# Expert weights: gate and up split once ahead and kept as halves, down streamed per tile

**Trace summary.** How to read it: one execution, slowest core, us unless ns; L and a number is a source line. 1 busy time by engine, 2 the same in 40 slices (tenths; PEclk the granted TensorE clock), 3 DMA queues, 4 the chain that set the end, 5 groups by cost and what they waited for, 6 DMA issues and landing times.

```text
span 1191.1 us, 24236 instructions
## 1 busy us (share of the span) xinstructions
PE 1128.1 (95%) x7883; PEld 954.6 (80%) x7883; DVE 884.1 (74%) x2014; ACT 812.5 (68%) x2283; POOL 728.9 (61%) x784
## 2 busy tenths in 40 slices
PE   8899999999989999999998899987999999998996
PEld 7788888888877888888877677777878888887875
DVE  5888888889863667666676688876778788945795
ACT  6888787878833655555555488883477888645884
POOL 4799889989750224234263677662268777753665
PEclk9999999999999999999999899998999999999999
DMA  7001000000102000000020124521343332321001
GB/s 285 1 19 32 19 32 18 13 18 18 19 1 71 1 2 1 1 2 1 2 89 19 63 81 133 237 76 36 91 99 47 52 54 46 54 45 63 1 20 53
DMA packets 40381, 57.06 MB, mean 48 GB/s; under 512 B 8432, under 2 KB 35056, under 8 KB 38608
## 3 DMA queue, kind: packets, MB, share of 16 engines
q1 hardware_dynamic: 31536, 45.43, 11.4%
q0 software_dynamic: 8736, 10.25, 5.4%
HBM read 43.93 MB, written 11.74 MB: 47 GB/s over the span
## 4 chain that ended last, share of the span: by engine, by line
PE 42%; issue 8%; ACT 7%; DVE 6%; POOL 5%; DMA 2%; POOLq 0%; ACTq 0%; DVEq 0%
PE bank L44 6%; PE bank L46 6%; PE bank L45 6%; PE bank L1811 5%; ACT x_prob L1401 4%; PE bank L847 2%; PE bank L875 2%; PE bank L858 2%; PE bank L1495 2%; PE bank L1511 1%; PE bank L154 1%; PE bank L1441 1%; PE bank L1803 1%; PE bank L2330 1%; POOL a_prob L1019 1%
## 5 line engine op out<-in xcount | busy, mean ns | idle before, releaser
L911 ACT ACTIVATE a_prob<-a_prob,a_neg_max 128x128 f32<-128x128 f32 x256 | 99.7, 391 | 116.6 <-DVE a_neg_max L957 116.6
L510 DVE SCALAR_TENSOR_TENSOR ssm_conv<-bank,conv_w,ssm_conv 128x508 f32<-128x508 f32 (+2 forms) x240 | 160.6, 732 | 13.3 <-ACT ssm_conv L400 13.3
L1019 POOL TENSOR_TENSOR a_prob<-a_prob,a_inv 128x512 f32<-128x512 f32 x64 | 66.6, 1041 | 138.8 <-DVE a_inv L962 138.8
L2029 DVE TENSOR_TENSOR e_w_lo<-expert_raw,e_w_hi 128x512 fp32r<-128x512 f32 x156 | 100.4, 685 | 23.9 <-ACT e_w_hi L1904 20.0
L674 POOL TENSOR_TENSOR ssm_u_lo<-ssm_conv,ssm_u_hi 128x512 fp32r<-128x512 f32 x80 | 101.5, 1293 | 23.7 <-ACT ssm_conv L410 23.7
L44 PE MATMUL bank<-w_out_hi,ssm_u_hi 128*128 128x256 f32 x320 | 92.5, 289 | 3.4 <-POOL ssm_u_lo L674 3.4
L1401 ACT ACTIVATE x_prob<-bank,x_neg_max 128x128 f32<-128x128 f32 x256 | 89.7, 401 | 6.7 <-DVE x_neg_max L1378 6.7
L1904 ACT ACTIVATE e_w_hi<-expert_raw 128x512 fp32r x156 | 89.1, 624 | 7.5 <-issue 5.2
L1283 POOL TENSOR_TENSOR x_prob<-x_prob,x_inv 128x512 f32<-128x512 f32 x64 | 66.9, 1052 | 40.4 <-DVE x_inv L1382 39.9
L46 PE MATMUL bank<-w_out_hi,ssm_u_lo 128*128 128x256 f32 x320 | 90.3, 282 | 0.0
L45 PE MATMUL bank<-w_out_lo,ssm_u_hi 128*128 128x256 f32 x320 | 90.0, 281 | 0.0
(11 more groups left out here) (370 smaller groups left out, 3613.1 us busy)
## 6 DMA issues: line engine op xcount, KB each, us to landing
expert_raw<-in_experts_laid SPq DMA_DIRECT2D x8, 1536.0 KB, 7.8
attn_raw<-in_attn_w_laid SPq DMA_DIRECT2D x1, 4096.0 KB, 17.9
w_in_raw<-in_L_attn_in_proj_w SPq DMA_DIRECT2D x5, 640.0 KB, 5.6
w_out_raw<-in_L_attn_out_proj_w SPq DMA_DIRECT2D x5, 512.0 KB, 3.9
x_res<-in_x SPq DMA_DIRECT2D x4, 512.0 KB, 5.5
x_res<-in_x SPq DMA_DIRECT2D x1, 2048.0 KB, 8.6
x_context<-in_ctx_t_laid SPq DMA_DIRECT2D x8, 256.0 KB, 3.7
z_rows<-x_kept_next_z SPq DMA_DIRECT2D x8, 256.0 KB, 2.3
```

Of the source, the lines that this page charges most:

```text
L510: op = dve.scalar_tensor_tensor(out=acc, in0=xs, scalar=conv_w[:, c, TAPS - 1 - back:TAPS - back], in1=acc, op0=ALU.mult, op1=ALU.add)
L911: e = act.activation(prob[:, m % 4, i, :], prob[:, m % 4, i, :], ACT.Exp, bias=neg_max[:, m % 4, i:i + 1], accum_out=total[:, m % 4, i:i + 1])
L1019: pool.tensor_tensor(prob[:, t % 4, :, :], prob[:, t % 4, :, :], inv[:, t % 4, :].unsqueeze(2).broadcast_to([P, 4, P]), ALU.mult).then_inc ...
L2029: dve.tensor_tensor(w_lo[:, i, k, :], W[:, bass.ds(at + ((GATE_AT, UP_AT)[i] + k * FFN), FFN)], w_hi[:, i, k, :].bitcast(F32), ALU.subtrac ...
```

**Timings so far.**

| what | value |
|---|---|
| median of the runs | 1193.34 us |
| the profiled execution, its span | 1191.1 us |
| TensorE busy over the span | 1128.1 us (95%) |
| VectorE, ScalarE, GpSimd busy | 884.1, 812.5, 728.9 us |
| self-attention | about 376 to 658 us |
| cross-attention | about 658 to 820 us |
| routing | about 820 to 852 us |
| expert tiles | about 852 to 1066 us |
| second layer | about 1070 to 1191 us |
| the weight split in the expert loop: high halves on ScalarE | 156 x 624 ns |
| the weight split in the expert loop: low halves on VectorE | 156 x 685 ns |
| DMA, hardware queue | 45.43 MB, 11.4% of 16 engines' span |

**Computes.**

```python
x = x + _L0_attn_ref(_layernorm(x), ...)          # five SSM layers, then 16-head causal self-attention
x = x + _L0_xattn_ref(_layernorm(x), ctx, ctx, ...)  # cross-attention, 16 heads
x = x + _L0_ffn_ref(_layernorm(x), router, gating, up, down)
x = x + _L1_attn_ref(_layernorm(x), Wq, Wk, Wv)
x = x + _L1_xattn_ref(_layernorm(x), ctx, ctx, ...)  # layer norms of the context inside
x = x + _L1_ffn_ref(_layernorm(x), rhs)           # int8 product

def _L0_ffn_ref(x, router_kernel_DE, kernel_gating_EDF, kernel_up_EDF, kernel_down_EFD):
    # D = 256, F = 512, E = 8 experts, each token goes to the 2 best
    logits_BSE = jnp.einsum('BSD,DE->BSE', x, router_kernel_DE)
    probs_BSE = jax.nn.softmax(logits_BSE, axis=-1)
    weights_BSK, indices_BSK = jax.lax.top_k(probs_BSE, 2)
    norm_weights_BSK = jax.nn.softmax(weights_BSK, axis=-1)
    one_hot_BSKE = jax.nn.one_hot(indices_BSK, num_classes=E)
    full_weights_BSE = jnp.sum(one_hot_BSKE * norm_weights_BSK[..., None], axis=2)
    act_BSEF = jax.nn.silu(jnp.einsum('BSD,EDF->BSEF', x, kernel_gating_EDF))
    fuse_BSEF = act_BSEF * jnp.einsum('BSD,EDF->BSEF', x, kernel_up_EDF)
    down_BSED = jnp.einsum('BSEF,EFD->BSED', fuse_BSEF, kernel_down_EFD)
    return jnp.einsum('BSED,BSE->BSD', down_BSED, full_weights_BSE)
```

**Change tried.** Gate's and up's weights are split once, in 32 pieces of 512 columns, in the ticks of self-attention: loaded raw, high half on ScalarE, low half on GpSimd, both stored to DRAM (`wide_rows`). During cross-attention the high halves of all experts and the low halves of five are loaded to stay; the other three low halves come after the last probabilities. In the tile loop the splitting is gone, and TensorE takes the halves at the tile's offset. The down weights are no longer resident: 512 KB of raw fp32 are loaded for each tile, two buffers deep. The room for the context, its keys and values is gone too: context rows are loaded in pairs and rows, and keys and values are stored to DRAM and loaded by the second layer. The residual x comes in two loads in self-attention. All copies of h's transposes go to ScalarE.

```diff
+    def pieces_at(m):
+        return [c for c in range(PIECES) if HALF_TICKS + c * 5 // 4 == m]
+    def sync(sp):
+        def load_piece(c):
+            e, i = divmod(c, PIECES_EACH)
+            sp.dma_start(split_raw[:, c % 2, :], io["experts_laid"][e][:, i * BANK:(i + 1) * BANK]).then_inc(pieces_loaded[c % 2], 16)
+        sp.dma_start(X[:, 0:EARLY_ROWS, :], io["x"][0:EARLY_ROWS].rearrange("b t d -> t b d")).then_inc(mem["attn_ln_loaded"], 16)
+        sp.wait_ge(prob_ready, 1)
...
+            sp.wait_ge(piece_low, c + 1)
+            sp.dma_start(store[:, HI, at], split_hi(c).bitcast(F32)).then_inc(pieces_stored[c % 2], 16)
+            sp.dma_start(store[:, LO, at], split_lo[:, c % 2, :].bitcast(F32)).then_inc(pieces_stored[c % 2], 16)
...
@@ self-attention, scalar, at the end of each tick
+            for c in pieces_at(m):
+                act.wait_ge(pieces_loaded[c % 2], 16 * (c // 2) + 16)
...
+                act.activation(split_hi(c), split_raw[:, c % 2, :], ACT.Copy).then_inc(piece_high, 1)
@@ self-attention, gpsimd, after the tick's probabilities
+            for c in pieces_at(m):
+                pool.wait_ge(piece_high, c + 1)
+                pool.tensor_tensor(split_lo[:, c % 2, :], split_raw[:, c % 2, :], split_hi(c).bitcast(F32),
+                                   ALU.subtract).then_inc(piece_low, 1)
...
@@ cross-attention, sync
             if G >= 3:
-                mem["load_expert"](sp, G - 3)
-        for e in range(PAIRS - 3, EXPERTS):
-            mem["load_expert"](sp, e)
+                load_resident(G - 3, HI)
+                load_resident(G - 3, LO)
+        for e in range(RESIDENT_EARLY, EXPERTS):
+            load_resident(e, HI)
...
+        for ready in pt_ready:
+            sp.wait_ge(ready, SEQS)
+        for e in range(RESIDENT_EARLY, EXPERTS):
+            if e == EXPERTS - 1:
+                sp.wait_ge(ot_ready, SEQS)
+            load_resident(e, LO)
@@ experts, sync
-        for G in range(GROUPS):
-            sp.dma_start(context[:, G * GS:(G + 1) * GS, :], io["ctx_1024"][G * GS:(G + 1) * GS].rearrange(
-                "b t d -> t b d")).then_inc(c_loaded[G], 16)
...
+        def load_down(t):
+            if t >= 2:
+                sp.wait_ge(down_ready, t - 1)
+            e = sp.value_load(expert_no[0:1, t:t + 1], min_val=0, max_val=EXPERTS - 1)
+            sp.dma_start(down_w[:, t % 2, :].unsqueeze(1), io["experts_laid"][bass.ds(e, 1)].rearrange("e p n -> p e n")[:, :, WIDE_COLS:]).then_inc(
+                down_loaded[t % 2], 16)
...
+        sp.wait_ge(weights_at_ready, 2)
+        for t in range(2):
+            load_down(t)
+        sp.wait_ge(share_ready, 1)
+        sp.dma_start(share_rows[0:SEQS * P * EXPERTS].rearrange("(b t e) a -> t b (e a)", t=P, e=EXPERTS),
+                     share[:, :, :]).then_inc(share_stored, 16)
+        for t in range(SLOT_TILES + 1):
+            if 2 <= t < SLOT_TILES:
+                load_down(t)
+            if t < PAIRS:
+                load_context_pair(t)
+            if C_TURN + 1 <= t < C_TURN + 1 + SEQS:
+                store_context(t - C_TURN - 1)
+            if C_TURN - 3 <= t < C_TURN - 3 + SEQS:
+                load_context_row(t - C_TURN + 3)
@@ experts, tensor
-        def widen(t, i, bank, ready):
+        def widen(t, at, start, bank, ready):
             for k in range(KD):
-                pe.wait_ge(w_split[i], t * KD + k + 1)
                 mm = product(pe, bank[:, :], [x[:, t % 2, k, :] for x in (rows_hi, rows_lo)],
-                             [x[:, i, k, :] for x in (w_hi, w_lo)], k == 0, k == KD - 1)
+                             [x[:, :, :].rearrange("p e n -> p (e n)")[:, bass.ds(at + (start + k * FFN), FFN)] for x in wide_w],
+                             k == 0, k == KD - 1)
...
-        def down(t, at):
+        def down(t):
+            pe.wait_ge(down_loaded[t % 2], 16 * (t // 2) + 16)
...
-                mm = pe.matmul(Y, h_t[:, t % 2, f, :], W[:, bass.ds(at + (DOWN_AT + f * D), D)],
-                               start=(f == 0), stop=(f == KF - 1))
+                mm = pe.matmul(Y, h_t[:, t % 2, f, :], down_w[:, t % 2, f * D:(f + 1) * D], start=(f == 0), stop=(f == KF - 1))
@@ experts, scalar
-        for i in range(2):
-            split_high(0, at, i)
         act.wait_ge(route_exp, 3)
         act.activation(col["e"][:, :], col["gap"][:, :], ACT.Exp).then_inc(route_done, 1)
+        act.wait_ge(share_ready, 1)
         act.activation(gate[:, 1, 0:SEQS], col["gap"][:, :], ACT.Silu)
         copy_rows(0)
         for t in range(SLOT_TILES + 1):
...
-            if t == 0:
-                split_high(1, at, 0)
+            if t >= 1:
+                copy_h(t - 1)
             if t < SLOT_TILES:
                 silu(t)
-            if t >= 1 and h_on_act(t):
-                copy_h(t - 1)
             if more:
-                if t > 0:
-                    split_high(t + 1, at, 0)
                 copy_rows(t + 1)
-                split_high(t + 1, at, 1)
                 copy_keys(t + 1)
@@ experts, vector
-        for i in range(2):
-            for k in range(KD):
-                split_low(0, at, i, k)
-        rows_low(0)
...
         dve.tensor_tensor(share[:, :, :], first_hot, second_hot, ALU.add).then_inc(share_ready, 1)
+        rows_low(0)
 
         for t in range(SLOT_TILES + 1):
             more = t + 1 < SLOT_TILES
-            if t >= 1 and not h_on_act(t):
-                copy_h(t - 1)
-            if more:
-                at = offset(dve, t + 1)
-                split_low(t + 1, at, 0, 0)
-            if t == 0:
-                rows_low(1)
             if t < SLOT_TILES:
                 fuse(t)
             if more:
-                if t > 0:
-                    rows_low(t + 1)
-                split_low(t + 1, at, 0, 1)
-                for k in range(KD):
-                    split_low(t + 1, at, 1, k)
+                rows_low(t + 1)
@@ second layer, sync
-            for G in range(PAIRS_EARLY, PAIRS):
-                mem["load_pair"](sp, G)
+            for G in range(PAIRS):
+                if G + PAIRS_EARLY < PAIRS:
+                    mem["load_pair"](sp, G + PAIRS_EARLY)
+                sp.dma_start(ck_t[:, :, G * PAIR:(G + 1) * PAIR, :], mem["ck_rows"][:, :, G * PAIR:(G + 1) * PAIR, :]).then_inc(
+                    context_loaded[G], 16)
+                sp.dma_start(cv[:, G * PAIR:(G + 1) * PAIR, :], mem["cv_rows"][:, G * PAIR:(G + 1) * PAIR, :]).then_inc(
+                    context_loaded[G], 16)
```

More of the change, by code:

```diff
@@ L726, in chunks_of @@
     return [x[:, i, :].rearrange("p (k n) -> p k n", k=chunks) for x in pair]
+EXPERTS = 8
+FFN = 512
+KF = FFN // P
+GATE_AT, UP_AT = 0, KD * FFN
+WIDE_COLS, DOWN_COLS = 2 * KD * FFN, KF * D
+PIECES_EACH = WIDE_COLS // BANK
+PIECES = EXPERTS * PIECES_EACH
+EARLY_ROWS = 8
+RESIDENT_EARLY = 5
 HEADS = 16
@@ L777, in stage_self_attention @@
     z_ready, zg_ready, shifted, x_ready = sem("z_ready"), sem("zg_ready"), sem("shifted"), sem("x_ready")
+    split_raw, split_lo = mem["split_raw"], mem["split_lo"]
+    split_hi = lambda c: ACT_T[HI][:, c % 2, 0:BANK]
+    sem2 = mem["used_again"]
+    pieces_loaded, pieces_stored = ([sem2(f"{name}{i}") for i in range(2)] for name in ("pieces_loaded", "pieces_stored"))
+    piece_high, piece_low, rest_loaded = sem2("piece_high"), sem2("piece_low"), sem2("rest_loaded")
+    of_pieces = [*pieces_loaded, *pieces_stored, piece_high, piece_low, rest_loaded]
     HALF_TICKS = 2 * GS
@@ L806, in split_at @@
         return unit if early or not unit or unit[0] < TICKS // 2 - 2 else None
+    def pieces_at(m):
[6 more added lines that the diff above has]
+        sp.wait_ge(prob_ready, 1)
+        for c in range(2):
+            load_piece(c)
+        for c in range(PIECES):
+            e, i = divmod(c, PIECES_EACH)
+            store, at = mem["wide_rows"][e], slice(i * BANK, (i + 1) * BANK)
+            sp.wait_ge(piece_low, c + 1)
+            sp.dma_start(store[:, HI, at], split_hi(c).bitcast(F32)).then_inc(pieces_stored[c % 2], 16)
+            sp.dma_start(store[:, LO, at], split_lo[:, c % 2, :].bitcast(F32)).then_inc(pieces_stored[c % 2], 16)
+            if c + 2 < PIECES:
+                load_piece(c + 2)
+        for stored in pieces_stored:
+            sp.wait_ge(stored, 16 * PIECES)
+        sp.dma_start(X[:, EARLY_ROWS:, :], io["x"][EARLY_ROWS:].rearrange("b t d -> t b d")).then_inc(rest_loaded, 16)
     def jobs_at(m):
@@ L1024, in gpsimd @@
                 i = b % 2
+                if b == EARLY_ROWS:
+                    pool.wait_ge(rest_loaded, 16)
                 pool.wait_ge(var_ready, b + 1)
@@ L1073 @@
 DVE_COPIES = (2,)
[L1077 to L1082, removed]
+KEPT_LOW = (("logit", [P, SEQS, EXPERTS], F32), ("iota", [P, SEQS, EXPERTS], F32), ("nought", [P, D], F32), ("ones", [P, P], F32),
+            ("earlier", [P, P], BF16), ("ones_bf", [P, P], BF16), ("lane", [P, P], BF16))
```

(93 more changed lines are left out.)

132 lines of the change are left out of this document (50 added, 82 removed).

**Outcome.** The edit cost 1.5% of the run time.

The changed kernel took 1212.26 us (median of 4 runs, 1210.56 to 1215.47) against 1194.82 us for the kernel before in the same runs: the ratio is 1.0152, with a 95% interval of 1.0128 to 1.0176. It is slower by about 17 us, where 1188 us had been forecast.

A forecast was written before the change was run, and what follows sets the result against it. TensorE was taken as the limit in self-attention and the steady expert loop. From 1193.3 us, 6 us won in the expert loop and 1 us lost in self-attention gave about 1188 us, range 1179 to 1206.

The forecast's parts named there:

- The charge of 1 us for self-attention: Self-attention: added splitting work fits in ScalarE's and GpSimd's idle time behind a full TensorE, costing 1 us.
- The gain of 5 to 6 us in the expert loop: Expert loop, mainly its start where TensorE idles 3.0 us: removed split and spread DMA burst take 5 to 6 us off.
- The price of DMA: Expert loop: 512 KB of down weights per tile, 384 KB more in context tiles, raise DMA share from 0.31 to about 0.8.
- the strongest way to slower: Expert loop: scatter-adds queue behind new loads, 0.6 us per tile over 37 tiles, ending near 1210 us; slower had chance 0.22.
- The second layer's loads run pairs ahead of use: Second layer: loads of keys and values are issued pairs ahead of their use; no cost in time was given.

**Why the prediction was wrong.**

The kernel was forecast at 1188 us, 6 us won in the expert loop and 1 us lost in self-attention, and took 1212.3 us.

**The charge of 1 us for self-attention was the step that failed.** It was argued from busy shares: 20 us more for ScalarE and 41 us more for GpSimd, both with time to spare, would fit behind a full TensorE. The stage took 10.0 us longer. The work did fit: with the same work and the same DMA, and only ScalarE's copy of the high half moved from the end of its tick to the head, the stage took 276.2 us against 275.9 before the change, and the whole kernel 1198.0 us. This is the main cause of the measured outcome: GpSimd runs its instructions in order, and the subtraction for a low half stood in its queue ahead of the next tick's probabilities, waiting for a copy that ScalarE made only at the end of its tick, behind the tick's exponentials and product copies. GpSimd stood 87.1 us in that wait, half idle by its busy share, and TensorE's transposes stood 9.6 us for the probabilities behind it. With the wait left in and the subtraction behind it cut to 8 of 512 columns, 7.0 of the 10.0 us came back, so the late start alone costs 3.0 us and the work that can only begin after it the rest. The Trainium skill, "PSUM — Partial Sum Buffer", section "Engine vs sequencer instructions", calls the queues of ScalarE, VectorE and GpSimd strictly first in, first out; the trace agrees: the normalisation at 485.61 us had its reciprocals at 479.7 us and came only after the late subtraction and two steps of the output. What was missed could have been read before: the wait on `piece_high` is in the diff, and ScalarE's copy stands there at the end of the tick. Busy shares tell how much work fits, not when the engine is let go.

**The gain of 5 to 6 us in the expert loop was too large.** The forecast saw rightly that the steady tiles are TensorE's: but for single tiles of up to 7.08 us they kept their 5.17 and 5.39 us, with VectorE's busy share fallen from 0.83 to 0.34. The start of the loop was to give 5 to 6 us, where TensorE had been idle for 3.0 us; it is still idle for 1.05 us there. Tiles 0 to 11 gave 1.8 us, by the starts of the gate-times-up products, and the rest of the loop took 2.8 us back. With the stream of down weights left out the loop from first to last SiLU took 200.3 us against 201.5 before: 1.2 us is what the loop won without the split when the down weights did not disturb it.

**The price of DMA was seen, and its size in the tile was not the one named.** The busy share of the DMA engines in the loop was forecast at about 0.8 and came to 0.82. The chain of scatter-adds, each waiting for the one before, did become a wait (22.3 us of GpSimd's time, 15 tiles), but it seldom reached TensorE: 3.4 us in the loop and 1.4 us at the last scatter came back without the stream, where the strongest way to slower had put 0.6 us on each of 37 tiles. That way ended near the measured time, at 1210 us, by luck: its cause made up less than a third of the loss.

**"The second layer's loads run pairs ahead of use" was true of the keys and values and missed the rows.** The loads of keys and values stand between the loads of the residual rows, and VectorE, in order again, waited 0.6 to 1.8 us for each of the later pairs of rows. With the rows put first, the kernel took 1209.3 us, and the first row maxima of the second layer's softmax came 2.1 us sooner after the last scatter.

With the copy moved, the rows first and the stream left out, all in one, the kernel took 1194.6 us, the same as before (ratio 0.9986, 0.9969 to 1.0004). Taking some 107 us of busy time off VectorE and 50 off ScalarE, which do not set the pace in that loop, changed the kernel's time by nothing that could be measured.

**What to carry to other kernels.**

Work put into an engine's idle time is free only if its inputs are there when its turn comes: look in each engine's order at what stands behind the new wait, and trace the wait back to the engine that sets the pace. Here moving a producer's copy from the end of its tick to the head was worth 10 us, with no work removed. Before streaming what was resident, ask which small transfers, each waiting for the one before, will run beside the stream, and issue loads in the order in which they are used: here the rows that are needed first stood behind keys and values that are needed later.

**What was not expected of the hardware.**

TensorE ran at the lower granted clock, half the full one (1.2 GHz against 2.4), for a few us at a time (0.50 of the full clock from 1103 to 1105 us in the changed kernel), and not in the same places in every run: just after the second layer's first row maxima it fell in four of seven profiled executions and not in three. The window of 6 us just ahead had TensorE busy for 2.60 us in the changed kernel and for 4.13 us in the run with the copy moved, the rows first and the stream left out, and the clock fell in both; in the run with only the rows first it had been busy for the same 4.13 us and the clock stayed. What decides it was not settled; eight products at the lower clock took 3.32 us against 1.99, so one such fall is worth over 1 us and two medians that differ by less than that say little.
